# The high halves of sixteen weight matrices in a kernel's ramp: those of the second matrices of eight experts made by GpSimd instead of ScalarE

### What does this kernel compute?

```python
x = x + 0.5 * ffn(layernorm(x))
x = x + attention(layernorm(x))
x = x + 0.5 * ffn(layernorm(x))

def ffn(x):
    probs = softmax(x @ Wr + br)
    top_vals, top_idx = top_k(probs, 3)
    ew = softmax(top_vals)
    for e in range(12):
        sel = top_idx == e
        w_e = sum(where(sel, ew, 0)) / max(count(sel), 1)
        h = relu(x @ w1[e] + b1[e])          # 256 -> 640
        h = h @ w2[e] + b2[e]                # 640 -> 256
        out += any(sel) * (w_e * h)
    ...                                      # a gate for each batch from the mean of out
    return out * (1 - 0.8 * (phi > 0.7))
```

### What was edited?

The high halves of the second matrices of experts 4 to 11 are made by a tensor_scalar of GpSimd, with a semaphore of their own. They stand in round b of GpSimd's program ahead of the gather of block b + 4. ScalarE still makes the high halves of the first matrices of these experts, and both of experts 0 to 3. The low halves stay on VectorE, which now waits for the one or the other semaphore.

```diff
+        SHARED = 4
...
+            def high_of_w2(e):
+
+                pool.wait_ge(w_in[e], 32)
+                pool.wait_ge(squares, 2 * e + 2)
+                pool.wait_ge(w_lo, e * 4 + 3)
+                nc.gpsimd.tensor_scalar(w2h[:, bass.ds(e * (2 * SLOT), SLOT)], W2[:, bass.ds(e * SLOT + SLOT, SLOT)],
+                                        scale_of(e, 1), None, ALU.mult).then_inc(w2_hi, 1)
...
                 for b in range(NB):
+                    if f == 0 and b < RAMP:
+                        if b == 0:
+                            pool.wait_ge(scaled, 1)
+                        if b == 1:
+                            pool.wait_ge(scaled, 2)
+                        high_of_w2(2 * b + SHARED)
+                        high_of_w2(2 * b + SHARED + 1)
                     if b + LAG < NB:
                         gather(f, b + LAG)
                     scatter(f, b)
...
-                for n, (raw, half) in enumerate(((W1, w1h), (W2, w2h))):
+                for n, (raw, half) in enumerate(((W1, w1h), (W2, w2h))[0:2 if e < SHARED else 1]):
                     act.wait_ge(w_lo, e * 4 + (2 * n + 1))
...
                 for n, (raw, cut) in enumerate(((W1, w1h), (W2, w2h))):
-                    dve.wait_ge(w_hi, e * 2 + (n + 1))
+                    if e < SHARED:
+                        dve.wait_ge(w_hi, e * 2 + (n + 1))
+                    elif n == 0:
+                        dve.wait_ge(w_hi, SHARED + e + 1)
+                    else:
+                        dve.wait_ge(w2_hi, e - SHARED + 1)
                     dve.wait_ge(w_lo, e * 4 + (2 * n + 2))
```

More of the change, by code:

```diff
@@ L322, in build @@
         w_hi = sem("w_hi")
+        w2_hi = sem("w2_hi")
         w_lo = sem("w_lo")
```

### What does the profiler show before the change?

The page is one execution under the profiler, slowest core; times in us unless marked ns, Lnnn a source line. Parts: engine busy times, 40 slices in busy tenths (PEclk is TensorE's granted clock), DMA queues, the critical chain, the costliest instruction groups (busy, mean ns, idle before and its releaser), DMA issues.

```text
span 775.6 us, 20410 instructions
## 1 busy us (share of the span) xinstructions
PE 616.6 (79%) x7344; PEld 532.3 (69%) x7345; DVE 461.6 (60%) x986; ACT 303.8 (39%) x892; POOL 322.4 (42%) x282
## 2 busy tenths in 40 slices
PE   1403566999999999649999997436999999999952
PEld 1302566999999998217888886326999999999711
DVE  6946898444444444257889887981444444444434
ACT  2918988244433334012323232434443334444200
POOL 1501335467777763101010100413677777776300
PEclk9999988899999999878999998558999999999995
DMA  9990623355444441740000000307544444444193
GB/s 300 372 381 29 174 66 76 96 145 140 115 115 115 122 116 49 249 140 12 1 0 0 0 2 1 109 14 181 111 114 116 117 119 118 122 115 105 52 319 114
DMA packets 109158, 90.01 MB, mean 116 GB/s; under 512 B 68544, under 2 KB 97728, under 8 KB 108736
## 3 DMA queue, kind: packets, MB, share of 16 engines
q1 hardware_dynamic: 97792, 58.58, 27.4%
q0 software_dynamic: 11328, 30.95, 13.0%
HBM read 52.27 MB, written 21.76 MB: 95 GB/s over the span
## 4 chain that ended last, share of the span: by engine, by line
PE 56%; DVE 15%; issue 9%; SPq 6%; ACT 6%; DMA 5%; DVEq 1%; POOL 1%; ACTq 0%; POOLq 0%
PE PS L847 55%; SPq L522 3%; DMA A<-expert_rows 2%; ACT A L754 2%; DVE W L1245 2%; SPq L463 1%; DVE A L1599 1%; ACT A L632 1%; DMA expert_rows<-A,place 1%; DMA X<-x 1%; DVE A L1298 1%; ACT A L735 1%; DVE A L1466 1%; DVE A L1308 1%; DVE A L1464 1%
## 5 line engine op out<-in xcount | busy, mean ns | idle before, releaser
L847 PE MATMUL PS<-A,W 128*128 128x128 f16 (+1 forms) x3796 | 250.5, 228 | 27.7 <-DVE W L1245 17.6
L847 PEld LDWEIGHTS PS<-A,W 128*128 (+1 forms) x3796 | 241.4, 107 | 36.0 <-DVE W L1245 19.1
L754 ACT ACTIVATE A<-PS,b1s 128x128 f32<-128x128 f32 x600 | 161.0, 389 | 226.8 <-PE PS L847 226.8
L847 PE MATMUL PS<-W,A 128*128 (+1 forms) x1898 | 237.1, 281 | 2.9 <-DVE A L1466 2.2
L547 POOL DMA_INDIRECT A<-xn_rows,token x118 | 167.0, 1416 | 123.6 <-DVE token L1425 64.9
L847 PEld LDWEIGHTS PS<-W,A 128*128 128x128 f16 (+1 forms) x1898 | 191.2, 104 | 28.6 <-issue 2.0
L1464 DVE CAST A<-A 128x1280 f16<-128x1280 f32 x58 | 48.2, 832 | 205.2 <-ACT A L754 186.9
L562 POOL DMA_INDIRECT expert_rows<-A,place x118 | 119.1, 1010 | 110.1 <-DVE A L1474 83.5
L847 PE MATMUL PS<-A 32*128 32x128 f32 (+3 forms) x1248 | 71.7, 286 | 35.4 <-ACT A L735 31.8
L847 PEld LDWEIGHTS PS<-A 32*128 32x128 f32 (+3 forms) x1248 | 57.3, 151 | 47.4 <-DVE A L1392 28.7
L1466 DVE TENSOR_TENSOR A<-A 128x1280 f16<-128x1280 f32 x58 | 86.6, 1492 | 2.0
(11 more groups left out here) (165 smaller groups left out, 405.6 us busy)
## 6 DMA issues: line engine op xcount, KB each, us to landing
W<-w SPq DMA_DIRECT2D x24, 640.0 KB, 10.6
A<-expert_rows SPq DMA_DIRECT2D x24, 512.0 KB, 8.8
xn_rows<-A SPq DMA_DIRECT2D x8, 512.0 KB, 7.1
A<-b SPq DMA_DIRECT2D x2, 1536.0 KB, 8.4
X<-x SPq DMA_DIRECT2D x4, 512.0 KB, 5.9
out<-X SPq DMA_DIRECT2D x8, 256.0 KB, 3.0
A<-xn_rows,token POOLq DMA_INDIRECT x118
expert_rows<-A,place POOLq DMA_INDIRECT x118
```

The costliest lines, as they stand in the source:

```text
L754: return nc.scalar.activation(into[q][:, (c * W + u) * P:(c * W + u + 1) * P], hidden(q, c)[:, u * P:(u + 1) * P], ACT.Relu, bias=b1s[:, b ...
L847: return nc.tensor.matmul(out_, l, r, start=start, stop=stop_, skip_group_check=True)
```

### How fast was the old version?

| | |
|---|---|
| time, median of 3 runs | 777.78 us (776.24 to 778.77) |
| the profiled execution: time, span | 777.38 us, 775.6 us |
| busy: TensorE, VectorE, ScalarE, GpSimd | 616.6, 461.6, 303.8, 322.4 us |
| L1245, low halves, VectorE | x48, 38.9 us in all, between 77.1 and 133.7 us |
| L640, high halves, ScalarE (128x1280) | x24, 32.0 us in all, 1370 ns each |
| VectorE starts the low halves of rounds 1, 2, 3 | 107.46, 117.79, 128.11 us |
| VectorE ends those of round 3 | 134.56 us |
| TensorE starts its first block after the ramp | 136.05 us |
| TensorE busy in each 10 us from 160 to 300 us | 10.00 us, granted clock 1.00 |
| TensorE busy from 90 to 140 us, by 10 us | 7.36, 6.17, 8.60, 6.48, 6.67 us |
| granted clock in the same stretches | 1.00, 0.66, 1.00, 0.83, 0.76 |

### Faster or slower?

New time over old: 1.0359, so slower.

| | before | after |
|---|---|---|
| time, median | 777.01 us (4 runs, 775.74 to 778.77) | 804.42 us (4 runs, 801.63 to 809.57) |
| ratio, 95% interval | | 1.0359 (1.0299 to 1.0419) |
| the profiled execution: time, span | 777.38, 775.6 us | 801.63, 799.6 us |
| end of the last low half | 134.56 us | 161.55 us |
| TensorE's first block after the ramp | 136.05 us | 163.05 us |

The kernel became 27.4 us slower. The trace has the whole of it in the ramp: the last low half and TensorE's first block after it are 27.0 us late, and the first block of call 1 is still 26.4 us late.

What follows compares the result with a forecast made beforehand. VectorE was taken to limit the ramp; losses of 3.8 us in round 1, about 3.9 us each in rounds 2 and 3 and none in round 0 sum to 11.5 us (slower estimate about 17). Forecast 790 us, range 784 to 799 us.

Steps and rivals of the forecast that it cites:

- VectorE bounds the ramp: In the ramp VectorE is the limit and TensorE full from 152.88 us; moving the last low half moves the end equally.
- The relief of ScalarE: Two high halves of 1.37 us per round leave ScalarE, giving back at most VectorE's 0.82 us per round.
- the first high half stands behind GpSimd's scatter: Round 1: GpSimd's first high half waits for block 0's scatter, ending at 110.8 us; VectorE, needing it at 109.1, stands until 112.8.
- The operation takes 1.6 us, by the rate of a cast: GpSimd's high half of 1280 columns: 1.6 us, the low end of an estimate from a 645 ns cast of 512 columns.
- The 11.5 us of the forecast: Ramp total with the 1.6 us operation: 3.8 us late in round 1, about 3.9 us each in rounds 2 and 3.
- the upper estimate: GpSimd's high half at 2.9 us, from a 1159 ns subtraction of 512 columns; the slower estimate's sum is about 17 us.
- GpSimd's second high half of a round hides behind VectorE's work: In round 1, repeated in rounds 2 and 3, GpSimd's second piece hides behind VectorE's work.
- In round 0 nothing is lost: In round 0 the scatter stands behind the high halves, so the loss is nothing.
- the order: What the change adds: GpSimd works in program order, so round 1's first high half follows block 0's scatter, ending at 110.8 us.

### Why the forecast had the direction and missed the size

The main cause of the 27.4 us: in the ramp VectorE is the engine that sets the pace, and GpSimd's multiplication of 128x1280 f32 by a scale for each partition takes 3.54 us and, while it runs, shuts out those operations of VectorE that are casts or small integer steps from SBUF or have two operands in SBUF, whether VectorE waits for its result or not. With the same eight operations added to the kernel before, on unrelated data and with nobody in the ramp waiting for them, it took 793.65 us in place of 776.52: 17.1 us by the shutting out alone. In the changed kernel VectorE waits for the first operation of rounds 1, 2 and 3 (16.5 us in all, of them 10.6 us for its own length and 5.8 us until it begins, behind the scatter), the second holds a low piece of VectorE's (128x640, a half of one low half) for 2.7 us each time, and in round 0 both hold other work, 5.8 us.

Point by point:

- *VectorE bounds the ramp, TensorE is full behind it, so the end moves with the last low half.* Right. The last low half came 27.0 us later, TensorE's first block behind the ramp 27.0 us later, and the medians differ by 27.4 us.
- *The relief of ScalarE is worth at most VectorE's 0.8 us per round.* Nothing contradicts it, but no run shows the worth of the relief. Three waits of 1.54, 0.82 and 0.81 us went away, and each time VectorE itself came later: its cast of round 0 was held from 0.83 to 3.52 us, and its low halves of rounds 1 and 2 ended late.
- *In rounds 1 to 3 the first high half stands behind GpSimd's scatter, and VectorE stands still until it is made.* Right in kind. It stood still 5.0, 5.8 and 5.8 us, and of these 1.4, 2.2 and 2.2 us passed before GpSimd's operation began.
- *The operation takes 1.6 us, by the rate of a cast, and 2.9 us by that of a subtraction.* This step failed. It took 3.54 us alone and 4.70 us with VectorE ahead of it; 1.9 us more than forecast in each of three waits is 5.8 us. With a plain cast in its place (1.26 us alone) the kernel took 790.24 us, 12.9 us above before. The 11.5 us of the forecast are near that in part by luck, since there too each round held VectorE about 1.0 us, which the forecast had at nothing. The chosen row was of another operation, and the upper estimate, from the slowest row at hand, was no bound either.
- *GpSimd's second high half of a round hides behind VectorE's work.* This failed too. VectorE never waited for its result, but one of VectorE's low pieces took 3.62 us in place of 0.88 while it ran, 8.2 us in three rounds.
- *In round 0 nothing is lost, since the scatter stands behind the high halves.* This failed: 3.8 us were lost, with no wait for GpSimd in it. With round 0 alone left to ScalarE, the kernel took 801.62 us, the last low half ended 3.8 us earlier, and VectorE's cast went back from 3.52 to 0.83 us.

The three failed steps, 5.8, 8.2 and 3.8 us, are 17.8 us, where the forecast of 11.5 us was 15.9 us short. Against them stands that GpSimd's operation began sooner than forecast: in round 1 it was 1.4 us behind VectorE's need, where the forecast's figures give 2.0.

The Trainium skill, SBUF — State Buffer, section Who interferes with whom, states that GpSimd's ports to SBUF are VectorE's second pair, for which GpSimd competes with a VectorE instruction that has two SBUF inputs (if GpSimd's reads SBUF) or is a cast or tensor_scalar in a two-port mode, and that the one which comes second blocks fully. On which operations are held the traces agree. The low piece (weights and high half from SBUF), the subtraction of the split, the cast and the small tensor_scalar from SBUF were each held until about GpSimd's end (they ended 0.03 to 0.91 us behind it); the small tensor_scalar that reads PSUM took its 0.17 us.

A rival was the order: that only the place behind the scatter costs. Taking the first high half ahead of the scatter gave 795.68 us, 19.2 us above before, so 8.2 of the 27.4 us came back while 13 us of waiting went away; the split's subtraction then took 4.25 and 4.56 us in place of 1.49. The waiting and the shutting out are not two terms that add up, since an operation that VectorE waits for cannot hold it a second time. The price of the order alone was not isolated: with ScalarE making these halves on GpSimd's signal the kernel took 788.17 us and VectorE was not held at all, but the halves then came late by ScalarE's own order (behind another high half and the relu), and not behind the scatter. The changed kernel's own trace gives 5.8 us of waiting before GpSimd's operation begins.

TensorE's granted clock fell too (mean 0.93 to 0.885). In part it was lower before the change could act: 0.50 and 0.65 in the two stretches of 10 us from 70 us, where it had been 1.00, with GpSimd's first operation at 90.91 us. It is not the cause of the delay: VectorE began the low halves of 88 us only 0.09 us later than before and then waited for TensorE nowhere in the ramp, TensorE waited for low halves 26.3 us between 88 and 160 us (12.2 us before), and from 170 us to the end of the blocks of call 0 it had its full clock. What of the 3.54 us is the scale read for each partition and what the multiplication was not tried.

### What carries over to other kernels?

Work moved from another engine to GpSimd is not free for VectorE, even with no dependency between them. Before moving it, list which of VectorE's operations read two operands from SBUF or are casts and tensor_scalars from SBUF, and count each overlap with GpSimd as lost time of VectorE, of up to the length of the GpSimd operation (here 2.7 to 3.2 us for one of 3.54 us alone). A VectorE operation that is held shows as a long busy time and not as idle time, so compare single durations of one form. And take that length from a row of the very same operation; where there is none, leave the range open above the slowest neighbouring row.

### What did the runs show of the hardware?

- A tensor_scalar of GpSimd with a scale for each partition, 128x1280, f32 to f16, took 3.54 us, 2.8 ns for a column; a cast of the same size took 1.26 us, 1.0 ns for a column. ScalarE takes 1.36 us for the scaled one. The Trainium skill, GPSIMD Engine Reference, section Engine selection, calls operations with one input roughly line-rate; the cast agrees, the tensor_scalar does not, and the measurement decides.
- The exclusion works both ways. GpSimd's operation grew from 3.54 to 4.70 us when low pieces of VectorE ran back to back as it began, and a later low piece then grew from 0.88 to 3.62 us. The recorded starts do not always tell who goes first: the low piece of 119.50 us began 0.52 us after GpSimd's operation and still took 0.88 us.
- It takes no shared tensor: GpSimd read X and wrote unused memory, and VectorE's eight low pieces on the weights took 12.03 and 9.29 us in place of 6.45.
